# A Mamba layer and a mixture of experts: loop over batches written out, bc_T copied a step later, GpSimd's scatter and deltas re-timed, a term split by halves

### Which function is being tuned?

```python
xz = layernorm(x) @ in_proj_w.T + in_proj_b;  x_in, z = split(xz)
x_conv = silu(causal_conv4(x_in) + conv_b)
dt_low, Bm, Cm = split(x_conv @ x_proj_w.T)
dt = softplus(dt_low @ dt_proj_w.T + dt_proj_b)
# for every token, inner channel d and state s
A_bar = exp(dt * A)
h = A_bar * h + (A_bar - 1) / A * B * x_conv
y = sum_s(h * C) + D * x_conv
x = x + (y * silu(z)) @ out_proj_w.T + out_proj_b
# experts: logits -> argmax -> softmax gate; the tokens of each expert through gelu(x W1 + b1) W2 + b2
x = x + gate * expert(layernorm(x))
```

### What does the change do?

The loop over batches is written out on TensorE, ScalarE, VectorE and GpSimd (SyncE, which issues the DMAs, keeps its loop). VectorE copies `bc_T` of the next batch after step 11, not 10. GpSimd builds delta group 0 of the next batch in step 12, not 11; group 1 in step 1 of its own batch, not step 15 of the batch before; group 3 in step 9, not 5 (group 2 goes from step 1 to 5). The scatter of a batch's rows moves from step 15 to steps 4 and 6 of the next body, two tiles each. Term 0 of a group is added by halves, in steps 0 and 1 of the next four, where both halves were added in step 1.

```diff
@@ -344,7 +344,7 @@
             for g in range(3):
                 load_c(0, 0, g)
             body(0, 0, first=True)
-            with sp.Fori(0, (NB - 2) // 2) as i:
+            for i in range((NB - 2) // 2):
                 body(2 * i + 1, 1)
                 body(2 * i + 2, 0)
             body(NB - 1, 1, last=True)
@@ -541,16 +541,16 @@
                                             skip_group_check=True)
                 last.then_inc(dv_ready, 1)
 
-            def add_term(n, g, term, tail=False):
+            def add_term(n, g, term, tail=False, halves=(0, 1)):
                 if term == 0:
                     pe.wait_ge(prod_pool, NP_ * n + g + 1)
                 elif tail:
                     pe.wait_ge(prod_vec, H * NV * n + vec_halves(4 * g + 4))
                 else:
                     pe.wait_ge(trio_added, GROUPS * n + g + 1)
-                if g == 0 and term == 0 and not early(n):
+                if g == 0 and term == 0 and halves[0] == 0 and not early(n):
                     pe.wait_ge(y_ready, n)
-                for h in range(H):
+                for h in halves:
                     weights = ident if term == 1 else diag[:, h, g, :]
                     nc.tensor.matmul(ysum[:, h, :], weights, prod[(2, 3)[term]][:, h, :],
                                      start=(g == 0 and term == 0), stop=(g == GROUPS - 1 and term == 1),
@@ -564,10 +564,12 @@
                     ahead_of = (b, p, s + 1) if s < S - 1 else (n, 1 - p, 0)
                     if ahead_of[0] is not None:
                         difference(*ahead_of, 0)
-                    if s >= 4 and s % 4 in (1, 2):
-                        add_term(b, s // 4 - 1, s % 4 - 1)
-                    elif s in (1, 2) and not first:
-                        add_term(b - 1, GROUPS - 1, s - 1)
+                    if s % 4 < 3 and (s >= 4 or not first):
+                        of, g = (b, s // 4 - 1) if s >= 4 else (b - 1, GROUPS - 1)
+                        if s % 4 < 2:
+                            add_term(of, g, 0, halves=(s % 4,))
+                        else:
+                            add_term(of, g, 1)
                     if ahead_of[0] is not None:
                         difference(*ahead_of, 1)
                     if first and s == 0:
@@ -628,7 +630,7 @@
             pe.wait_ge(setup, 5)
             q_matmul(0, 0)
             body(0, 0, first=True)
-            with pe.Fori(0, (NB - 2) // 2) as i:
+            for i in range((NB - 2) // 2):
                 body(2 * i + 1, 1)
                 body(2 * i + 2, 0)
             body(NB - 1, 1, last=True)
@@ -879,7 +881,7 @@
                 for h in range(H):
                     decay(0, 0, s, h)
             body(0, 0, first=True)
-            with act.Fori(0, (NB - 2) // 2) as i:
+            for i in range((NB - 2) // 2):
                 body(2 * i + 1, 1)
                 body(2 * i + 2, 0)
             body(NB - 1, 1, last=True)
@@ -1205,7 +1207,7 @@
                         statistics(n, q)
                     if t is not None and s == 3:
                         finish_y(t, q)
-                    if n is not None and s == 10:
+                    if n is not None and s == 11:
                         copy_bcT(n)
                     if n is not None and s == 13:
                         softplus_sum(n, q, 0)
@@ -1260,7 +1262,7 @@
             softplus_sum(0, 0, 0)
             softplus_sum(0, 0, 1)
             body(0, 0, first=True)
-            with dve.Fori(0, (NB - 2) // 2) as i:
+            for i in range((NB - 2) // 2):
                 body(2 * i + 1, 1)
                 body(2 * i + 2, 0)
             body(NB - 1, 1, last=True)
@@ -1386,11 +1388,11 @@
                                         const("out_b").unsqueeze(1).to_broadcast([P, TILES, DM]),
                                         ALU.add).then_inc(res_ready, 1)
 
-            def scatter(t):
+            def scatter(t, tiles=range(TILES)):
                 pool.wait_ge(placed, 9 * t + 8)
                 pool.wait_ge(xn2_ready, t + 1)
                 pool.sem_inc(wait_carrier)
-                for j in range(TILES):
+                for j in tiles:
                     nc.gpsimd.indirect_dma_start(rows_d, bass.IndirectOffsetOnAxis(ap=slot_i[:, j:j + 1], axis=0),
                                                  row[:, j, :], None, bounds_check=ROWS - 1,
                                                  oob_is_err=False).then_inc(scattered, 16)
@@ -1409,22 +1411,20 @@
                         add_pair(b, s // 4)
                     if n is not None and s == 1:
                         rstd(n)
-                    if t is not None and s == 1:
-                        build_delta(b, 2)
+                    if t is not None and s in (1, 5, 9):
+                        build_delta(b, 1 + s // 4)
                     if t is not None and s == 3:
                         residual_bias(t)
                     if t is not None and s == 4:
                         times_gate(t, 1 - p)
-                    if t is not None and s == 5:
-                        build_delta(b, 3)
+                    if t is not None and t > 0 and s in (4, 6):
+                        scatter(t - 1, (s - 4, s - 3))
                     if t is not None and s == (8 if last else 9):
                         rstd_2(t)
-                    if n is not None and s == 11:
+                    if n is not None and s == 12:
                         build_delta(n, 0)
-                    if t is not None and s == (12 if last else 15):
+                    if last and s == 12:
                         scatter(t)
-                    if n is not None and s == 15:
-                        build_delta(n, 1)
 
             nc.gpsimd.memset(pad[:, :], 0.0).then_inc(pad_zero, 1)
             pool.wait_ge(pad_zero, 1)
@@ -1439,7 +1439,7 @@
             for g in range(4):
                 build_delta(0, g)
             body(0, 0, first=True)
-            with pool.Fori(0, (NB - 2) // 2) as i:
+            for i in range((NB - 2) // 2):
                 body(2 * i + 1, 1)
                 body(2 * i + 2, 0)
             body(NB - 1, 1, last=True)
```

### What did one profiled run look like?

How to read it: one execution, slowest core, us unless ns; L and a number is a source line. 1 busy time by engine, 2 the same in 40 slices (tenths; PEclk the granted TensorE clock), 3 DMA queues, 4 the chain that set the end, 5 groups by cost and what they waited for, 6 DMA issues and landing times.

```text
span 742.7 us, 12238 instructions
## 1 busy us (share of the span) xinstructions
PE 635.0 (85%) x3704; PEld 472.8 (64%) x3704; DVE 583.5 (79%) x998; ACT 383.3 (52%) x702; POOL 463.2 (62%) x284
## 2 busy tenths in 40 slices
PE   3679988999699869987998799869987798798994
PEld 1257656676467656765666567656765576487994
DVE  5088799779777988797878798888779899777663
ACT  2645665286237724662566355735484341285662
POOL 1274449764894489448944894579466966155553
PEclk9869999999899989999999899999999999999998
DMA  4320132032302130223023301330042032325330
GB/s 163 126 117 0 69 118 72 0 116 72 100 0 116 72 100 0 105 81 99 0 74 112 100 0 47 139 99 0 2 169 77 24 143 93 121 80 144 95 100 15
DMA packets 24941, 58.69 MB, mean 79 GB/s; under 512 B 3118, under 2 KB 17458, under 8 KB 20800
## 3 DMA queue, kind: packets, MB, share of 16 engines
q1 hardware_dynamic: 21376, 50.40, 20.3%
q0 software_dynamic: 3088, 7.39, 2.8%
q10 hardware_dynamic: 432, 0.40, 0.2%
HBM read 49.47 MB, written 9.22 MB: 79 GB/s over the span
## 4 chain that ended last, share of the span: by engine, by line
PE 52%; DVE 15%; issue 12%; POOL 7%; ACT 7%; DMA 4%; DVEq 1%; SPq 1%; POOLq 0%; ACTq 0%
PE dv L539 19%; PE ysum L555 11%; PE bank L416 8%; DVE dv L987 4%; DVE prod L1006 4%; POOL big L1354 2%; PE bank L452 2%; PE bank L437 2%; PE bank L426 2%; PE bank L444 2%; PE ysum L668 2%; PE dv L654 2%; POOL rows_d L1394 2%; POOL prod L1375 2%; DVE k_pool L987 2%
## 5 line engine op out<-in xcount | busy, mean ns | idle before, releaser
L539 PEld LDWEIGHTS dv<-big,xcT 128*128 128x128 f32 x2048 | 264.8, 200 | 124.8 <-DVE prod L1006 70.2
L539 PE MATMUL dv<-big,xcT 128*128 128x129 f32 (+1 forms) x2048 | 284.4, 289 | 54.8 <-DVE prod L1006 54.7
L987 DVE TENSOR_TENSOR_SCAN dv<-dv,a_bar 128x512 f32<-128x512 f32 x192 | 232.5, 1219 | 36.5 <-PE dv L539 27.8
L812 ACT ACTIVATE a_bar<-dt,neg_a 128x512 f32<-128x512 f32 x256 | 168.3, 713 | 107.3 <-DVE dv L987 57.3
L1006 DVE SCALAR_TENSOR_TENSOR prod<-dv,inv_a,big 128x512 f32<-128x512 f32 x192 | 139.4, 726 | 16.1 <-POOL prod L1375 16.1
L1364 POOL TENSOR_TENSOR prod<-k_pool,big 128x1024 f32<-128x1024 f32 x32 | 75.5, 2358 | 103.3 <-DVE k_pool L987 103.3
L1354 POOL TENSOR_TENSOR big<-pack,bc_T 128x2064 f32<-128x2064 f32 x32 | 119.4, 3737 | 24.5 <-DVE bc_T L951 24.4
L1375 POOL TENSOR_TENSOR prod<-prod 128x1024 f32<-128x1024 f32 x31 | 73.1, 2359 | 35.3 <-DVE prod L1006 35.0
L987 DVE TENSOR_TENSOR_SCAN k_pool<-dv,a_bar 128x512 f32<-128x512 f32 x64 | 77.7, 1214 | 4.9 <-PE dv L539 4.9
L1369 POOL TENSOR_TENSOR prod<-prod 128x1024 f32<-128x1024 f32 x31 | 73.1, 2359 | 0.0
L555 PE MATMUL ysum<-prod,diag 128*128 128x512 f32 x128 | 68.5, 662 | 0.0
(11 more groups left out here) (177 smaller groups left out, 796.1 us busy)
## 6 DMA issues: line engine op xcount, KB each, us to landing
big<-c_scratch SPq DMA_DIRECT2D x32, 1024.0 KB, 5.6
big<-experts_d SPq DMA_DIRECT2D x8, 578.0 KB, 4.3
x_in<-x_d SPq DMA_DIRECT2D x8, 256.0 KB, 5.0
x_res<-x_d SPq DMA_DIRECT2D x8, 256.0 KB, 6.2
xcT<-rows_d SPq DMA_DIRECT2D x15, 129.0 KB, 2.1
skip<-rows_d SPq DMA_DIRECT2D x15, 129.0 KB, 2.2
gate_z<-rows_d SPq DMA_DIRECT2D x10, 129.0 KB, 2.1
rows_d<-pad POOLq DMA_DIRECT2D x1, 1032.0 KB, 10.9
```

Source lines behind the costliest of these rows:

```text
L539: last = nc.tensor.matmul(to[:, j * P:j * P + w], xcT[p][:, j, h * P:(h + 1) * P], delta[:, s, j, 0:w], start=(j == 0), stop=(j == TILES - 1),
L812: nc.scalar.activation(a_bar[(2 * s + h) % RING][:, :], dt[p][:, h, :], ACT.Exp, scale=neg_a[:, at:at + 1]).then_inc(abar_ready, 1)
L987: nc.vector.tensor_tensor_scan(to, dv[h][s % 2][:, :], a_bar[(2 * s + h) % RING][:, :], 0.0, ALU.add, ALU.mult).then_inc(scanned, 1)
```

### How fast was the old version?

| what | value |
|---|---|
| median of 3 runs | 742.12 us (740.94 to 742.91) |
| profiled execution, its span | 744.54 us, 742.7 us |
| TensorE matmul busy, granted clock | 635.0 us (85%), 0.947 |
| VectorE busy | 583.5 us (79%) |
| ScalarE busy | 383.3 us (52%) |
| GpSimd busy | 463.2 us (62%) |
| chain that ended last | PE 52%, DVE 15%, issue 12%, POOL 7%, ACT 7%, DMA 4% |
| TensorE busy in 342 to 417 us (one batch) | 67.31 us |
| VectorE idle before the copy of bc_T, 8 times | 41.8 us |
| GpSimd's delta builds, 32 times | 119.4 us, 3737 ns each |

### Faster or slower?

New time over old: 0.9666, so faster.

The kernel after takes 718.18 us (median of 4, 715.33 to 720.52) against 742.51 us before (median of 4): ratio 0.9666, 95% interval 0.961 to 0.9721. That is 24.3 us less. The profiled executions took 715.33 and 744.54 us and their spans are 713.5 and 742.7 us; their difference of 29.2 us is a few microseconds above that of the medians.

What follows compares the result with a forecast made beforehand. The chain of waits lies mostly on TensorE; only stretches off it can give time. Boundaries about 20 us plus the later copy 9 us make 29 us at best, TensorE taking part back: 716 us, 706 to 731 us.

Steps and rivals of the forecast that it cites:

- The main cause: Batch boundary: GpSimd's scatters and 3.68 us delta delay its sum; moving them behind it saves VectorE 3.3 us.
- The boundaries: Seven batch boundaries together: about 20 us gained, the first and last being less sure.
- a jump: Loop's back edge: VectorE's unexplained loss of 2.53 us taken for the jump, which writing out the loop removes.
- the later copy: Around bc_T: copied a step later, VectorE's scans start earlier; 1.3 us gained seven times, 9 us.
- the split term: TensorE around bc_T: half a term (0.86 us) fills a hole before the wait for ScalarE, so its chain follows.
- The 3.2 us a boundary: Loop's back edge: 0.65 us of VectorE's wait plus its 2.53 us loss, together 3.2 us gained.
- The scatter in steps 4 and 6: GpSimd, steps 4 and 6: added scatters (5 us) replace a 3.7 us delta, end before a 3.1 us hole, cost nothing.
- Stalls from written-out code, the way to 745 us: All engines wait for instructions: 4 us in each of eight batches, 745 us; slower by over 0.3%: chance 0.08.

### Why the prediction came true, and where its reasons did not

The forecast was 716 us (706 to 731), a gain of 29 us at best of which TensorE would take some back; 718.18 us was measured, 24.3 us less than before. The main cause held, but the total is in part luck. The boundaries were given 20 us, 5 of them for a jump that cost nothing, and the later copy 9; taken out one at a time, GpSimd's order was worth 27 us, the later copy 4, and the split term, which had no price, 9. These add up to some 40 us and not to 24, so they are no shares of one sum.

**The main cause, GpSimd's order at the batch boundary: right.** The prediction said that scatter, one delta build and the sum of three products stood in a row on GpSimd, that VectorE waited 3.3 us for the sum, and that moving the first two away frees that. Measured from the last scan of a batch to TensorE's difference behind the product that had waited, the boundary fell from 15.83 to 12.34 us, 3.5 us a batch, and VectorE's waits for the sum, 16.1 us in all, went to nothing. They stood at six boundaries and not at seven: the first had none. With GpSimd's order alone put back, all else as changed, the kernel took 744.98 us against 743.12 us of the kernel before (ratio 1.0033): the rest of the change is worth nothing without it. Of the two moves it is the delta that counts. With only the scatter back in step 15 the kernel took 713.41 us, which is not slower than the changed kernel's 718.18 us: the sum then ends just before VectorE asks for it. With only the delta back it took 737.34 us, and that by a way the prediction did not have: the sum is not late (GpSimd idles 2.75 us before it), but a cast of VectorE that usually takes 0.14 us lasts 3.41 us, until the delta ends.

**The clock, not in the sum.** The prediction counted a wait at its length. With GpSimd's order put back TensorE idled 4.03 us at the boundary and four matmuls behind that took 3.23 us, not 1.88, at a granted clock of 0.76 over 7 us, that is with part of them at 1.2 GHz. Where the lower clock followed the wait, removing the wait was worth more than 3.5 us: batches of before of 77.4 and 77.2 us beside those of 75.6. Counted behind the wait alone, up to VectorE's finish of y, this is 3.3 of the 30.5 us that the six batches gained, and 13.4 of the 33.4 us that they lost again with GpSimd's order put back. That the wait brings the lower clock is likely, not shown: with the scatter alone put back it came once behind a wait of 0.61 us.

**The jump at the loop's back edge: wrong.** VectorE lost 2.53 us there to nothing that the profile shows, and the prediction booked that plus 0.65 us of waiting as gained at the back edge, the 2.53 us by writing the loop out. The step that failed is the addition: the 2.53 us ran alongside GpSimd's scatter, delta and sum, 10.9 us at either kind of boundary, and VectorE would have waited them out anyway. With the loop alone written out (on all engines but SyncE) the kernel took 743.3 us against 743.12 (ratio 1.0013, 0.9989 to 1.0037), and VectorE's wait at the former back edge grew from 0.65 to 3.31 us. The 3.2 us a boundary came out right for a wrong reason: it is GpSimd's chain that was shortened there too. That the gap at a back edge belongs to the jump is borne out by its absence in the written-out kernel. Whether it would cost now that GpSimd is out of the way was not tried.

The Trainium skill, "Runtime: NRT & Kernel Launch", section Instruction fetch mechanics, says that a taken branch whose target is outside the prefetched window stalls the fetch. The gap of 2.53 us at the back edge, gone with the loop, agrees, though the trace does not show what VectorE waited for. The same section of the Trainium skill gives the stall as one reason to unroll fully where possible; in this kernel's time that did not show (743.3 against 743.12 us).

**The later copy of bc_T: right in kind, 1.3 us a batch was too much.** The prediction had VectorE's second scan wait only for a difference of TensorE and so gain 1.3 us. Putting copy and delta group 0 back cost 0.72 us a batch, 722.05 against 718.18 us. VectorE came earlier, but TensorE's chain behind ScalarE, 10.72 us, then set the end of that stretch.

**The split term: right in kind, under-sized.** It had been given no term of its own, only the task to let TensorE keep up. With both halves in one step the kernel took 726.83 us, 9 us more. The stretch behind ScalarE's copy grew by 0.9 us, and in three of six batches another 1.7 to 2.0 us came on top, with the granted clock at 0.59 over 3 us and 0.64 over the next 6 (0.79 over 8 us in the changed kernel). Two parts that lie on two engines that finish close together can each cost something when taken out; their shares don't add up.

**The scatter in steps 4 and 6 costs nothing: wrong in one body.** In the bodies of the middle VectorE's residual had no wait for it, and most batches take 71.2 us with it there, 71.3 to 71.5 with it back. In the last body the residual comes a step earlier and waited 4.02 us for the scatter's transfers to finish with the tile that it overwrites; that body took 62.67 us, 59.24 before and 58.64 with the scatter back in step 15.

**Stalls from written-out code, the way to 745 us: did not happen.** With the loop alone written out nothing was lost.

### What carries over to other kernels?

Where two engines are late at the same point, removing the loss of the one that would be waiting anyway buys nothing: ask of every gap what would have ended last without it. When work is moved on GpSimd, look at what its instruction locks out and at what still reads the tile, not only at whether its time fits into a hole; a 3.7 us delta fitted before the sum and still cost some 3 us a batch. And in special bodies (first, last) check the moved work against steps that are numbered differently there.

### What did the runs show of the hardware?

A VectorE cast from SBUF to SBUF, of only 128 x 4 elements, did not run beside an addition or a delta build of GpSimd: it took 0.14 or 0.17 us with GpSimd free, 0.60 us when an addition of GpSimd had that long to go, and 2.10 to 3.41 us at the six boundaries where it met a delta build of 3.7 us, ending with it each time. Scans and the products with one input in PSUM ran beside the same builds at their usual 1.22 and 0.73 us. In the kernel before the scatter waited for these casts, and so kept the delta behind them.

The Trainium skill, "SBUF — State Buffer", section Who interferes with whom, says that VectorE's copies and casts can, in modes that use two ports, take a port pair shared with GpSimd, as an exclusive lock held for a whole instruction, and that the later of the two fully blocks. The 3.41 us agree with it; which mode the cast ran in no run here shows.

TensorE's granted clock went to 0.76 over 7 us after an idle time of 3.30 us at one boundary of the kernel before, while at another, after 2.82 us, it stayed at 1.00. Nor does the length of the wait alone decide it: with the scatter alone put back, it went to 0.76 over 7 us behind a boundary whose waits (0.90, 0.61, 1.03 and 0.61 us) are within 0.01 us those of a boundary of the changed kernel that stayed at 1.00. What else decides it stays open here.
